# A ternary cross attention with its context kept on chip, bias rows inside the product and scores taken directly

## The chip, the cores and the metric

The kernel runs on one core of a Trainium2 chip. The metric is the device time of one launch in microseconds (us), the median of several runs. TensorE multiplies matrices, VectorE (DVE), ScalarE (ACT) and GpSimd (POOL) do the elementwise work, SyncE (SP) issues the DMAs.

## What is computed

A stack of twelve layers updates 128 latent rows of 256. The change touches the fourth only, `l1x`, a cross attention against 12544 context rows of 192. Every linear map in it has ternary weights and activations rounded to 8 bits with one scale for the whole tensor:

```python
def bitnet_linear(x, W, b):
    w_scale = jnp.maximum(jnp.mean(jnp.abs(W)), 1e-05)
    qW = jnp.sign(W) * (jnp.abs(W) > 0.5 * w_scale)
    i_scale = jnp.maximum(jnp.max(jnp.abs(x)), 1e-08) / 127.0
    qx = jnp.clip(jnp.round(x / i_scale), -128.0, 127.0)
    return qx @ qW.T * (w_scale * i_scale) + b
vis = bitnet_linear(context, W_d2v, b_d2v)              # 192 -> 256
image_embeds = bitnet_linear(vis, W_img, b_img)         # 256 -> 256
fused = bitnet_linear(text, W_txt, b_txt)
for Wa, ba in ((W_att0, b_att0), (W_att1, b_att1)):
    kv = bitnet_linear(image_embeds, Wa, ba)            # 256 -> 128
    k = jnp.concatenate([kv, kv], axis=-1)
    attn = jax.nn.softmax(fused @ k.T / 16, axis=-1)
    fused = fused + 0.1 * attn @ k
h = jax.nn.relu(bitnet_linear(concat([fused, mean(image_embeds)]), W_f1, b_f1))
return bitnet_linear(h, W_f2, b_f2)
```

Because the scale of an activation is a maximum over all of it, the rounding of `vis` can begin only when all of `vis` has been seen, and that of `image_embeds` only when all of that has been seen.

## The kernel before

Each engine runs its own program in order; they meet at semaphores. `S.link` issues an instruction and makes its engine wait for its end; `S.at(engine, step)` is the semaphore value of a named step of another engine. The context is cut into 28 chunks of 448 rows, held transposed (channels on partitions). `slots(engine, (fn, lag), ...)` writes a software pipeline over the chunks: in slot s it calls each function for chunk s + lag, in the order given.

**Entry** (`l1x_dve`, L1517 to L1541). VectorE sums the absolute values of the seven weight matrices, GpSimd adds over the partitions, VectorE makes all seven ternary (L1536 compares, L1537 compares and subtracts), writes the ones into `KV`, and `scale_of` derives the context's rounding factor from its maximum.

**Pass one, "vis"**. SyncE loads a chunk into one of two f32 buffers `b1`, `b2` (L1319, L1320); the next load of a buffer waits for the cast. VectorE multiplies by the factor and adds MAGIC, 1.5 x 2^23, which rounds (L1545, L1546); ScalarE subtracts MAGIC and writes bf16 (L1334, L1335); TensorE forms `vis` in four products, two of them with 64 rows (`mm`, L205); ScalarE scales and adds the bias (L1345); VectorE takes the absolute maximum of the chunk (L1564) and merges it into a running one (L1567).

**Pass two, "img"**. The context is loaded, rounded, cast (now on VectorE, L1577, L1578) and multiplied again; ScalarE scales (L1345), VectorE rounds `vis` (L1555), ScalarE casts it into `qs` on chip (L1353), TensorE forms `image_embeds` in four products, ScalarE scales it and sums it over the chunk (L1363), VectorE takes the maximum (L1564).

**Pass three, "quant"**. TensorE forms `image_embeds` again from `qs`, ScalarE scales it, VectorE rounds it (L1555) and casts it over `qs` (L1584).

**Text**. Maximum, rounding, transpose and product of the 128 text rows, then the first query `fhT` (L1597 to L1614).

**Twice scores and softmax**. Per chunk TensorE forms `kv` transposed, ScalarE scales it and adds the bias (L1383), TensorE multiplies it in f32 by the query, ScalarE copies the scores (L1388), VectorE takes the running maximum (L1618, L1621). Then, per 896 rows, ScalarE takes exponents (L1394), TensorE transposes them (L194), forms `kv` again and sums (L1489).

**Tail**. Mean of `image_embeds`, the feed-forward's two products, and the residual.

Weights of a layer are loaded by one DMA each (L2273) while an earlier layer runs; the l1x load is issued after the loads of the layer before.

Of the kernel before, what the change touches and what calls it, by code (L numbers as in the profile page):

```python
# [25 lines left out]
def columns(sizes):  # L26

    at, out = 0, {}
    for name, n in sizes:
# [11 lines left out]
            ("b_d2v", 2), ("b_img", 2), ("b_txt", 256), ("b_att0", 1), ("b_att1", 1), ("r_att0", 128),  # L41
            ("r_att1", 128), ("b_f1", 1024), ("b_f2", 256)],
# [74 lines left out]
def program(nc, d, upto, known, found):  # L117
    ctx = ExitStack()
    with ctx:
# [1096 lines left out]
        tern_all = wa[:, TERN:TERN + 4096].bitcast(BF16)  # L1216

        def tern(name):
            a, k, n = TW[name]
            return tern_all[:, a:a + k * n].rearrange("p (k n) -> p k n", k=k)  # L1220

        qs = bigb[:, 0:2 * NKV].rearrange("p (c n) -> p c n", c=2)
        Sst = big[:, NKV:2 * NKV]

        b1, b2 = area(NKV, 2, CHUNK), area(NKV + 896, 2, CHUNK)
        q1, q2 = area(NKV + 1792, 2, CHUNK, dt=BF16), area(NKV + 2240, 2, CHUNK, dt=BF16)
        vis = [area(NKV + 2688 + 896 * u, 2, CHUNK) for u in range(2)]
        img = [area(NKV + 4480 + 896 * u, 2, CHUNK) for u in range(2)]

        wsp = wb[:, 0:8192]  # L1230
        kvT = wsp[:, 0:896].rearrange("p (u n) -> p u n", u=2)
        Pb, PTb = wsp[:, 896:1792], [wsp[:, 1792:2688], wsp[:, 6416:7312]]
        PT_AT = (0, 5 * 512)
        KV = wsp[:, 2688:2688 + 7 * 129].rearrange("p (t n) -> p t n", t=7)
        fus = wsp[:, 3600:4112]
        fh = wsp[:, 4112:4240]
        fhT = wsp[:, 4240:4368]
        fq = wsp[:, 4368:5392]
        fqT = wsp[:, 5392:6416].bitcast(BF16)[:, 0:1024]
        isum = sb("isum", [128, 2 * CHUNKS])  # L1240
        wsc = sb("wsc", [128, 24])
# [4 lines left out]
        bit_in = [sem(f"l1x_chunk_loaded{i}") for i in range(2)]  # L1246
# [9 lines left out]
        STAGE_BASE = {("img", x): CHUNKS for x in ("ctx_rounded", "ctx_cast", "vis_product", "vis_out", "max_taken")}  # L1256
        STAGE_BASE |= {("quant", x): CHUNKS for x in ("img_product", "img_out", "vis_rounded", "features_cast")}
        STAGE_BASE |= {("kv1", x): CHUNKS for x in ("kv_product", "kv_out", "score_product", "score_out", "score_max")}
        stage_sem = {x: sem("l1x_" + x) for x in ("ctx_rounded", "ctx_cast", "vis_product", "vis_out", "max_taken",
                                                   "vis_rounded", "features_cast", "img_product", "img_out",  # L1260
                                                   "kv_product", "kv_out", "score_product", "score_out", "score_max")}
        max_found = sem("l1x_max_found")

        def stage(x, p, m):

            return stage_sem[x], m + (1 + STAGE_BASE.get((p, x), 0))

        def slots(engine, *order):

            most = max(lag for _, lag in order)  # L1270

            def slot(s, odd):
                for fn, lag in order:
                    if not isinstance(s, int) or 0 <= s + lag < CHUNKS:
                        fn(s + lag, (odd + lag) % 2)
            for s in range(-most, 2):
                slot(s, s % 2)
            pairs = (CHUNKS - most) // 2
            with engine.Fori(1, pairs) as i:
                slot(i * 2, 0)  # L1280
                slot(i * 2 + 1, 1)
            for s in range(2 * pairs, CHUNKS):
                slot(s, s % 2)

        def later(m):

            return not isinstance(m, int) or m >= 2
# [19 lines left out]
        def per_chunk(engine, fn, start=1, n=CHUNKS):  # L1307
            with engine.Fori(start, n // 2) as i:
                fn(i * 2, 0, False)
                fn(i * 2 + 1, 1, False)  # L1310

        def l1x_sp():
            for p, base in (("vis", 0), ("img", CHUNKS)):
                def load(m, u, first):
                    if not first:
                        sp.wait_ge(*stage("ctx_cast", p, m - 2))
                    elif base:
                        sp.wait_ge(*stage("ctx_cast", "vis", CHUNKS - 1))
                    sp.dma_start(b1[:, u, :], ctx_chunk(0, m)).then_inc(bit_in[u], 16)  # L1319
                    sp.dma_start(b2[0:65, u, :], ctx_chunk(1, m)).then_inc(bit_in[u], 16)  # L1320
                if not base:
                    sp.wait_ge(*DVE_S.at("dve", "xn", "l1x"))
                load(0, 0, True)
                load(1, 1, True)
                per_chunk(sp, load)

        def l1x_act(S):
            def ctx_cast(p):
                def do(m, u):

                    act.wait_ge(*stage("ctx_rounded", p, m))
# [77 lines left out]
        def l1x_pe(S):  # L1409
            def vis_product(p):  # L1410
                def do(m, u):
                    pe.wait_ge(*stage("ctx_cast", p, m))
                    if later(m):
                        pe.wait_ge(*stage("vis_out", p, m - 2))
# [1131 lines left out]
```

## Time and profile before

| | |
|---|---|
| median of 3 runs | 3350.98 us (3346.77 to 3352.37) |
| the profiled execution | 3353.05 us |
| its span, first to last instruction | 3350.9 us |
| mean granted TensorE clock | 0.863 |
| TensorE, VectorE, ScalarE, GpSimd busy | 2587.1, 1784.4, 1670.0, 496.8 us |

The span exceeds every engine's busy time because twelve layers run one after another with different limits. So a view by stretch is needed for a change to one layer: for each stretch it gives the busy time of each engine, the granted clock of TensorE as a share of 2.4 GHz, and the DMA's share and rate. A group by line gives the count and the mean duration of like instructions, and what ended the idle time before them. Successive instructions of one engine overlap a little, so a step is better priced from start to start in the timeline where it shows both.

### The profile page before, as it was taken

What the parts mean: (1) busy time and instruction counts of PE and PEld (TensorE: products, weight loads), DVE (VectorE), ACT (ScalarE), POOL (GpSimd) and SP (SyncE); (2) the same over time, 40 slices, a digit from 0 to 9 for tenths busy, and PEclk for the clock granted to TensorE, in tenths of its full rate; (3) what the DMA queues carried; (4) which work ended last, traced back from release to release, by engine and by line L of the source; (5) the groups of instructions that cost most, each with busy time, mean ns of one, the idle gap of its engine ahead of it and who ended that gap; (6) DMA issues with size and microseconds to landing.
All of it is one profiled execution on the core that took longest, in us unless ns stands there. A gap on an engine that the chain in (4) does not pass through costs nothing.

```text
span 3350.9 us, 57782 instructions
## 1 busy us (share of the span) xinstructions
PE 2587.1 (77%) x21227; PEld 1569.3 (47%) x21228; DVE 1784.4 (53%) x2379; ACT 1670.0 (50%) x2178; POOL 496.8 (15%) x346
## 2 busy tenths in 40 slices
PE   5887994847779730588799999999983777899456
PEld 2334553711236630333477776777763333555335
DVE  6997674277663356599622222222225899100553
ACT  4886890057776300011266666666630677797000
POOL 2220000000000007000133333333310221000000
PEclk8998996755689855699999999999985999999778
DMA  4648871633100026111122222222202454775232
GB/s 153 192 158 194 202 177 52 241 89 90 50 0 0 3 86 190 49 42 45 48 72 71 71 71 67 71 71 71 71 19 101 146 168 145 154 150 137 45 75 89
DMA packets 203537, 329.00 MB, mean 98 GB/s; under 512 B 49860, under 2 KB 147352, under 8 KB 202152
## 3 DMA queue, kind: packets, MB, share of 16 engines
q1 hardware_dynamic: 198312, 310.76, 33.2%
q0 software_dynamic: 5120, 16.78, 1.8%
q8 instruction: 73, 1.20, 0.2%
q14 instruction: 32, 0.26, 0.0%
HBM read 274.36 MB, written 53.12 MB: 98 GB/s over the span
## 4 chain that ended last, share of the span: by engine, by line
PE 54%; DVE 25%; issue 10%; ACT 5%; DMA 2%; POOL 2%; DVEq 1%; SPq 0%; ACTq 0%; POOLq 0%
PE ps L205 25%; PE ps L876 12%; PE ps L523 5%; PE ps L514 5%; DVE big L578 4%; DVE newmax L953 4%; DVE big L588 3%; PE ps L1489 2%; POOL big L1880 1%; PE ps L194 1%; ACT big L1363 1%; ACT big L431 1%; PE ps L1161 1%; PE ps L2126 1%; DMA big<-in_ctxT 1%
## 5 line engine op out<-in xcount | busy, mean ns | idle before, releaser
L205 PE MATMUL ps<-big 128*128 128x512 f16 (+8 forms) x3708 | 756.2, 352 | 69.3 <-POOL big L696 49.7
L975 DVE TENSOR_TENSOR big<-big 128x1024 f16<-128x1024 f32 x196 | 240.2, 1225 | 587.6 <-ACT big L795 587.6
L205 PEld LDWEIGHTS ps<-big 128*128 128x128 f16 (+3 forms) x3708 | 363.3, 110 | 382.7 <-issue 122.6
L876 PE MATMUL ps<-big 128*128 128x193 f16 x4704 | 424.5, 247 | 0.0
L431 ACT ACTIVATE big<-ps 128x1024 f32<-128x1024 f32 x392 | 400.2, 1024 | 44.6 <-PE ps L514 17.7
L876 PEld LDWEIGHTS ps<-big 128*128 128x128 f16 x4704 | 398.1, 97 | 46.8 <-DVE big L975 0.5
L999 POOL TENSOR_TENSOR big<-big 128x578 f16<-128x578 f32 x196 | 291.3, 1487 | 806.2 <-ACT big L801 806.2
L794 ACT ACTIVATE big<-ps 128x1024 f16<-128x1024 f32 x196 | 200.5, 1023 | 308.2 <-PE ps L205 308.2
L205 PE MATMUL ps<-big,weights_even 128*128 (+5 forms) x620 | 228.2, 476 | 113.5 <-ACT big L1335 49.6
L578 DVE TENSOR_REDUCE big<-ps 128x896 f32 (+1 forms) x224 | 242.9, 1084 | 15.5 <-PE ps L477 11.3
L523 PE MATMUL ps<-big 128*17 128x128 f32 x6272 | 247.1, 275 | 5.1 <-DVE big L640 1.4
L514 PE MATMUL ps<-big 98*128 98x256 f16 x1568 | 239.5, 276 | 2.4 <-ACT big L431 2.4
L398 ACT ACTIVATE big<-ps 128x896 f16<-128x896 f32 x224 | 205.1, 916 | 66.0 <-PE ps L477 35.1
L953 DVE TENSOR_REDUCE newmax<-ps 128x4 f32<-128x1792 f32 x112 | 218.5, 2004 | 4.1 <-PE ps L841 4.1
L205 PEld LDWEIGHTS ps<-big,weights_even 128*128 128x128 bf16 (+3 forms) x620 | 71.1, 118 | 276.6 <-issue 203.1
L795 ACT ACTIVATE big<-ps 128x1024 f32<-128x1024 f32 x196 | 199.9, 1020 | 0.0
L477 PE MATMUL ps<-big 64*128 64x448 f16 x896 | 133.7, 369 | 83.8 <-DVE big L578 72.1
L840 PE MATMUL ps<-big 128*128 128x448 f16 x448 | 161.2, 360 | 33.3 <-DVE newmax L953 27.2
L523 PEld LDWEIGHTS ps<-big 128*17 128x17 f32 x6272 | 137.8, 97 | 89.7 <-issue 71.2
L640 DVE TENSOR_SCALAR big<-big 128x1024 f32<-128x1024 f32 x196 | 133.5, 693 | 73.0 <-ACT big L431 73.0
L514 PEld LDWEIGHTS ps<-big 98*128 98x128 f16 x1568 | 122.4, 98 | 95.8 <-issue 82.2
L588 DVE TENSOR_TENSOR big<-big 128x896 f16<-128x896 f16 x224 | 163.5, 731 | 0.0
(396 smaller groups left out, 2967.0 us busy)
## 6 DMA issues: line engine op xcount, KB each, us to landing
big<-in_ctx_tiles SPq DMA_DIRECT2D x196, 289.0 KB, 2.8
big<-keys_split SPq DMA_DIRECT2D x336, 112.0 KB
values<-big SPq DMA_DIRECT2D x28, 952.0 KB, 6.8
big<-values SPq DMA_DIRECT2D x56, 476.0 KB
keys_split<-big SPq DMA_DIRECT2D x56, 448.0 KB, 3.5
big<-in_ctxT SPq DMA_DIRECT2D x42, 448.0 KB, 6.9
big<-in_ctxR SPq DMA_DIRECT2D x42, 448.0 KB, 5.9
big<-in_ctxT SPq DMA_DIRECT2D x84, 224.0 KB
```

What stands on the lines that cost most here:

```text
L205: last = nc.tensor.matmul(out, a, b, start=(i == 0), stop=(i == len(pairs) - 1))
L398: nc.scalar.activation(heads(copies[:, q % 2, :], 2), ps[:, 2:4, 0:448], ACT.Copy, scale=1.0 / 16).then_inc(set_copied, 1)
L431: nc.scalar.activation(P16[:, k % PR, :], psf[:, k % 2 * 1024:k % 2 * 1024 + 1024], ACT.Exp).then_inc(p16_done, 1)
L514: last = nc.tensor.matmul(ps[:, k % 2 * 2 + k4 // 2, k4 % 2 * 256:k4 % 2 * 256 + 256], KS[0:98, u, k4, n], Qst[0:98, a:a + 256], start=Tru ...
L523: last = nc.tensor.matmul(ps[c:c + 17, 4 + half, j // 4 * 128:j // 4 * 128 + 128], VS[:, (half * BLOCKS + k // PER_BLOCK) % KEYS_RING, a:a ...
L578: nc.vector.tensor_reduce(maxes[:, bass.ds(b * 2 + q // 4, 1), 2 * (q % 4):2 * (q % 4) + 2].rearrange("p o h -> p (o h)"), ps[:, 0:2, 0:44 ...
L588: nc.vector.tensor_tensor(m, m, heads(copies[:, q % 2, :], 2), ALU.max).then_inc(set_folded, 1)
L794: nc.scalar.activation(Ph[:, u, :], src, ACT.Exp).then_inc(ph_done, 1)
L876: last = nc.tensor.matmul(ps[:, 4 + j // 2, j % 2 * 193:j % 2 * 193 + 193], part[:, u, j * 128:j * 128 + 128], src[:, 384:577], start=Fals ...
L953: nc.vector.tensor_reduce(newmax[:, u, 4 * g:4 * g + 4], ps[:, 4 * (g % 2):4 * (g % 2) + 4, 0:CHUNK], AX, ALU.max).then_inc(max_red_done, 1)
L975: nc.vector.tensor_tensor(Pl[:, u, :], P[:, u, :], Ph[:, u, :], ALU.subtract).then_inc(lo_done, 1)
L999: nc.gpsimd.tensor_tensor(parts[:, r, 1, :], packed[:, r, :], parts[:, r, 0, :], ALU.subtract).then_inc(tile_lo, 1)
```

## The change

It rewrites the stages of `l1x`; nothing else in the kernel is touched but the list of its weights and the order of GpSimd's reductions (text first).

- Pass one writes the rounded context, as 16-bit integers, into `qs`, which holds all 12544 rows on chip. Pass two reads it there: the second load, rounding and cast are gone. Four staging buffers replace two.
- The biases of `d2v` and `img` are divided by the product's scale, split in three bf16 parts and placed in three more weight rows (64 to 66). For `vis` the matching rows of `qs` are ones, written once by ScalarE, so the second product has 67 rows; for `image_embeds` there is a third product of 3 rows per bank, against a row block of ones. Nine short VectorE instructions (`bias_rows`) form them, once in the entry, once between passes one and two.
- The maxima of `vis` and `image_embeds` are taken on the unscaled products in PSUM, per chunk into a column of `cmax`, with one reduction at the end.
- Rescale and rounding are one ScalarE copy by one factor (`fac`) and one VectorE step that adds and subtracts MAGIC and writes 16 bits.
- In the entry only d2v, txt and img are made ternary. att0 and att1, and the transposed att0 and att1 that are loaded as well, follow between passes one and two; f1 and f2 follow in 24 pieces of 256 columns inside pass three.
- The text product moves to the entry, the first query between passes two and three.
- Scores: the query is multiplied once by the ternary matrix (`G`, split in two f16 parts), and G by the rounded `image_embeds` directly, eight products per pair of chunks with no `kv` in between. The scale moves into the exponent.

The added lines that matter (the removed ones are in the functions printed above; a line of "..." marks what is left out):

```diff
+        STAGED = 4
+        staged = area(NKV, STAGED * 2 * CHUNK).rearrange("p (r c n) -> p r c n", r=STAGED, c=2)
...
+            def load(m, r):
+                since(sp, ctx_cast, m, STAGED)
+                sp.dma_start(staged[:, r, 0, :], d["ctxT1"][:, at_chunk(m)]).then_inc(bit_in[r], 16)
+                sp.dma_start(staged[0:64, r, 1, :], d["ctxT2"][0:64, at_chunk(m)]).then_inc(bit_in[r], 16)
...
+            def ctx_to_16(m, r):
+                act.wait_ge(ctx_rounded, m + 1)
+                nc.scalar.activation(qs[:, 0, at_chunk(m)], staged[:, r, 0, :], ACT.Copy, bias=-MAGIC)
+                nc.scalar.activation(qs[0:64, 1, at_chunk(m)], staged[0:64, r, 1, :], ACT.Copy, bias=-MAGIC
+                                     ).then_inc(ctx_cast, 1)
+            def vis_out(m, r):
+                act.wait_ge(vis_product, m + 1)
+                since(act, vis_cast, m, STAGED)
+                u = r % 2
+                nc.scalar.activation(staged[:, r, :, :], ps[:, 2 * u:2 * u + 2, 0:CHUNK], ACT.Copy, scale=fac[:, 0:1]
+                                     ).then_inc(vis_scaled, 1)
+            def img_out(m, r):
+                act.wait_ge(img_product, m + 1)
+                since(act, img_cast, m, STAGED)
+                u = r % 2
+                for o in range(2):
+                    last = nc.scalar.activation(staged[:, r, o, :], ps[:, 4 + 2 * u + o, 0:CHUNK], ACT.Copy,
+                                                scale=fac[:, 1:2], accum_out=isum[:, bass.ds(m * 2 + o, 1)])
+                last.then_inc(img_scaled, 1)
...
+            def vis_of(bank, m):
+                for o in range(2):
+                    c = slice(o * 128, o * 128 + 128)
+                    last = mm(ps[:, bank + o, 0:CHUNK], [(tern("d2v")[:, 0, c], qs[:, 0, at_chunk(m)]),
+                                                         (tern("d2v")[0:67, 1, c], qs[0:67, 1, at_chunk(m)])])
+                return last
+            def img_of(bank, m):
+                for o in range(2):
+                    c = slice(o * 128, o * 128 + 128)
+                    last = mm(ps[:, bank + o, 0:CHUNK],
+                              [(tern("img")[:, k, c], qs[:, k, at_chunk(m)]) for k in range(2)]
+                              + [(img_rows[64:67, c], ones3[64:67, :])])
+                return last
...
+            def vis_second(m, r):
+                since(pe, vis_scaled, m, 2)
+                vis_of(2 * (r % 2), m).then_inc(vis_product, 1)
...
+            S.eng.wait_ge(*S.at("dve", "img_rows"))
+            tile_slots(pe, CHUNKS, STAGED, (img_first, 0), (vis_second, 2))
...
+                def scores(j, u):
+                    since(pe, score_out, j, 2, a * PAIRS)
+                    for k in range(2):
+                        last = mm(ps[:, 2 * u + k, 0:CHUNK],
+                                  [(G[:, s, c, :], qf[:, c, bass.ds(j * 896 + k * CHUNK, CHUNK)])
+                                   for s in range(2) for c in range(2)])
+                    last.then_inc(score_done1, 1)
+                tile_slots(pe, PAIRS, 2, (scores, 0))
...
+            def bias_rows(name, dst, step):
+                r = slice(64, 67)
+                j = TNAMES.index(name)
+                S.link(nc.vector.reciprocal(flag[r, 3:4], osc[r, j:j + 1]))
+                S.link(nc.vector.tensor_scalar(b32[r, :], W(l, "r_" + name)[r, :], flag[r, 3:4], None, ALU.mult))
+                S.link(nc.vector.tensor_copy(b16[r, :], b32[r, :]))
+                S.link(nc.vector.tensor_tensor(b32b[r, :], b32[r, :], b16[r, :], ALU.subtract))
+                S.link(nc.vector.tensor_copy(b16b[r, :], b32b[r, :]))
+                S.link(nc.vector.tensor_tensor(b32c[r, :], b32b[r, :], b16b[r, :], ALU.subtract))
+                S.link(nc.vector.tensor_scalar(b32[r, :], b16[r, :], ident[r, 64:65], None, ALU.mult))
+                S.link(nc.vector.scalar_tensor_tensor(b32[r, :], b16b[r, :], ident[r, 65:66], b32[r, :],
+                                                      ALU.mult, ALU.add))
+                S.link(nc.vector.scalar_tensor_tensor(dst, b32c[r, :], ident[r, 66:67], b32[r, :],
+                                                      ALU.mult, ALU.add), step)
+            for name in ("d2v", "txt", "img"):
                 a, k, n = TW[name]
+                ternarise(name, tern_flat(name), wb[:, a:a + k * n])
+            scale_of(S, None, 3, ["txt"], "txt")
             S.link(nc.vector.tensor_copy(red[:, 7:8], cabs[:, 0:1]), "ctx_local")
+            S.link(nc.vector.tensor_copy(tq, xn[:, :]))
+            quantise(S, tq, tq, 3, "txt_q")
             scale_of(S, None, 0, ["d2v"], "ctx")
+            bias_rows("d2v", tern("d2v")[64:67, 1, :], None)
...
+            def rounded(m, r):
+                dve.wait_ge(bit_in[r], (m - r) * 8 + 32)
+                for c, p in ((0, 128), (1, 64)):
+                    last = nc.vector.tensor_scalar(staged[0:p, r, c, :], staged[0:p, r, c, :], inv[0:p, 0:1], MAGIC,
+                                                   ALU.mult, ALU.add)
+                last.then_inc(ctx_rounded, 1)
+            def vis_max(m, r):
+                dve.wait_ge(vis_scored, m + 1)
+                u = r % 2
+                nc.vector.tensor_reduce(cmax[:, bass.ds(m, 1)], ps[:, 2 * u:2 * u + 2, 0:CHUNK],
+                                        mybir.AxisListType.XY, ALU.max, apply_absolute_value=True).then_inc(vis_maxed, 1)
...
             for a in range(2):
+                at, k, n = TW[f"att{a}"]
+                ternarise(f"att{a}", tern_flat(f"att{a}"), wb[:, at:at + k * n])
+                ternarise(f"att{a}", W(l, f"att{a}T"), W(l, f"att{a}T"))
+            scale_of(S, None, 1, ["img"], "vis")
+            S.link(nc.vector.tensor_tensor(fac[:, 0:1], osc[:, 0:1], inv[:, 1:2], ALU.mult), "vis_scale")
+            bias_rows("img", img_rows[64:67, :], "img_rows")
+            def vis_to_16(m, r):
+                dve.wait_ge(vis_scaled, m + 1)
+                nc.vector.tensor_scalar(qs[:, :, at_chunk(m)], staged[:, r, :, :], MAGIC, MAGIC, ALU.add, ALU.subtract
+                                        ).then_inc(vis_cast, 1)
...
+            def query(a):
+                S.link(nc.vector.tensor_tensor(fh, fus[:, 0:128], fus[:, 128:256], ALU.add), f"fh{a}")
                 S.eng.wait_ge(*S.at("pe", f"fhT{a}"))
+                S.link(nc.vector.tensor_copy(fhT, ps[:, 0, 0:128]), f"fhT{a}")
+                S.eng.wait_ge(*S.at("pe", f"G{a}"))
+                src = ps[:, 1, 0:256].rearrange("p (c q) -> p c q", c=2)
+                S.link(nc.vector.tensor_copy(G[:, 0, :, :], src))
+                S.link(nc.vector.tensor_tensor(G[:, 1, :, :], src, G[:, 0, :, :], ALU.subtract), f"G{a}")
+            query(0)
+            scale_of(S, None, 2, ["att0", "att1"], "img")
+            S.link(nc.vector.tensor_scalar(fac[:, 2:4], osc[:, 3:5], 1.0 / 16.0, None, ALU.mult))
+            S.link(nc.vector.tensor_tensor(fac[:, 1:2], osc[:, 1:2], inv[:, 2:3], ALU.mult), "img_scale")
+            def img_to_16(m, r):
+                dve.wait_ge(img_scaled, m + 1)
+                nc.vector.tensor_scalar(qf[:, :, at_chunk(m)], staged[:, r, :, :], MAGIC, MAGIC, ALU.add, ALU.subtract
+                                        ).then_inc(img_cast, 1)
+            def piece(m, r, j):
+                a = m * 256 + TW["f1"][0]
+                src, t_ = wb[:, bass.ds(a, 256)], less[:, r % 2, 0:256]
+                dst = wa[:, TERN:TERN + 4096].bitcast(BF16)[:, bass.ds(a, 256)]
+                nc.vector.tensor_scalar(t_, src, wsc[:, 16 + j:17 + j], None, ALU.is_lt).then_inc(tern_done, 1)
+                dve.wait_ge(tern_done, m * 2 + 1)
+                nc.vector.scalar_tensor_tensor(dst, src, wsc[:, 8 + j:9 + j], t_, ALU.is_gt, ALU.subtract
+                                               ).then_inc(tern_done, 1)
```

## Rows read from the trace of the kernel before

**Rows 1.** Stretches of the layer: length, engines' busy time (instructions), granted clock, DMA.

```profile
662.50:698.30 35.80, 0.69 (x2) 0.29 (x2) 31.23 (x44) 0.00 (x0) 1.42 (x3) 0.52 0.23 82
698.30:775.30 77.00, 56.22 (x112) 11.54 (x112) 55.33 (x112) 63.67 (x112) 0.00 (x0) 0.50 0.42 126
776.70:903.90 127.20, 93.86 (x224) 24.90 (x224) 91.72 (x197) 100.63 (x196) 0.00 (x0) 0.55 0.24 71
905.40:948.80 43.40, 27.88 (x112) 10.70 (x112) 35.69 (x56) 37.41 (x56) 0.00 (x0) 0.93 0.00 0
948.80:955.60 6.80, 1.77 (x5) 0.60 (x5) 3.63 (x14) 0.00 (x0) 0.35 (x1) 0.50 0.00 0
955.60:993.40 37.80, 36.99 (x112) 15.47 (x112) 20.99 (x54) 32.35 (x56) 0.00 (x0) 0.93 0.00 0
993.40:1053.00 59.60, 50.93 (x493) 45.80 (x493) 17.89 (x24) 28.84 (x44) 0.00 (x0) 0.97 0.00 0
```

**Rows 2.** The weight loads: issue time of the layer's own, landing of all.

```profile
L2273 SPq DMA_DIRECT2D weights_odd<-in_w_l1x x1: 412/412/412, 636.5 to 636.5; - x1
...
L2273 SPq DMA_DIRECT2D weights_odd<-in_w_l1f x1: 352/352/352, 1171.5 to 1171.5; - x1
...
DMA to landing us min/median/max: 2.2/9.2/19.9
```

**Rows 3.** Groups of pass one: line, operation, count, busy, mean ns, idle before.

```profile
L1564 DVE TENSOR_REDUCE flag<-big 128x1 f32<-128x896 f32 x28 | 30.1, 1076 | 2.5 <-ACT big L1345 2.5
L1334 ACT ACTIVATE big<-big 128x448 bf16<-128x448 f32 x28 | 16.1, 575 | 54.3 <-DVE big L1546 54.2
...
L1545 DVE TENSOR_SCALAR big<-big,inv 128x448 f32<-128x448 f32 x28 | 12.7, 453 | 18.2 <-DMA big<-in_ctxT 18.1
```

**Rows 4.** Timeline of VectorE in the entry: start, duration, instruction.

```profile
679.44 0.49 DVE L1536 TENSOR_SCALAR big<-weights_odd,wsc 128x512 f32<-128x512 f32 x1
...
683.37 0.35 DVE L1536 TENSOR_SCALAR big<-weights_odd,wsc 128x256 f32<-128x256 f32 x1
683.76 0.48 DVE L1537 SCALAR_TENSOR_TENSOR weights_even<-weights_odd,wsc,big 128x256 bf16<-128x256 f32 x1
...
685.19 2.35 DVE L1536 TENSOR_SCALAR big<-weights_odd,wsc 128x4096 f32<-128x4096 f32 x1
...
696.02 0.81 DVE L1539 MEMSET weights_odd<- 128x903 f32 x1 [0.26 <-DVE weights_even L1537]
...
698.31 0.45 DVE L1545 TENSOR_SCALAR big<-big,inv 128x448 f32<-128x448 f32 x1
698.68 0.44 DVE L1546 TENSOR_SCALAR big<-big,inv 65x448 f32<-65x448 f32 x1
```

**Rows 5.** The page's groups: 896 columns read from PSUM, ScalarE and VectorE.

```profile
L578 DVE TENSOR_REDUCE big<-ps 128x896 f32 (+1 forms) x224 | 242.9, 1084 | 15.5 <-PE ps L477 11.3
...
L398 ACT ACTIVATE big<-ps 128x896 f16<-128x896 f32 x224 | 205.1, 916 | 66.0 <-PE ps L477 35.1
```

**Rows 6.** Timeline of TensorE's weight loads in pass two, one per product.

```profile
784.27 0.15 PEld L205 LDWEIGHTS ps<-big,weights_even 128*128 128x128 bf16 x1 [0.22 <-issue]
784.64 0.15 PEld L205 LDWEIGHTS ps<-big,weights_even 128*128 128x128 bf16 x1 [0.22 <-issue]
...
789.16 0.09 PEld L205 LDWEIGHTS ps<-big,weights_even 64*128 64x128 bf16 x1 [0.20 <-issue]
789.46 0.10 PEld L205 LDWEIGHTS ps<-big,weights_even 128*128 128x128 bf16 x1 [0.20 <-issue]
```

**Rows 7.** Group and timeline row of 66-row products in another layer.

```profile
L205 PE MATMUL ps<-big 66*128 66x512 f16 x122 | 46.6, 382 | 0.0
...
1700.39 2.33 PE L205 MATMUL ps<-big 128*128 128x512 f16 x10
```

**Rows 8.** Groups by line: the cast of pass three, the exponent of the softmax.

```profile
L1584 DVE TENSOR_SCALAR big<-big 128x896 f32 x24 | 15.0, 627 | 3.7 <-DVE big L1555 2.0
...
L1394 ACT ACTIVATE weights_odd<-big,red 128x896 f32 x13 | 13.6, 1042 | 2.3 <-PE ps L194 2.1
```

**Rows 9.** Timeline of TensorE where pass three begins.

```profile
905.45 5.63 PE L205 MATMUL ps<-big,weights_even 128*128 128x448 bf16 x16 [4.47 <-DVE osc L1296]
```

More of the change, by code:

```diff
@@ new lines, in program @@
+        less = area(NKV + 3584, 2, 512)
+        b32, b32b, b32c = (area(NKV + 4608 + 256 * i, 256) for i in range(3))
+        b16, b16b = (area(NKV + 5376 + 128 * i, 256, dt=BF16) for i in range(2))
+        img_rows, ones3 = area(NKV + 5632, 256, dt=BF16), area(NKV + 5760, CHUNK, dt=BF16)
+        wsp = wb[:, 0:8192]
+        tq, tqT = wsp[:, 0:256], wsp[:, 256:384].bitcast(BF16)
+        fus = wsp[:, 512:1024]
+        fh, fhT = wsp[:, 1024:1152], wsp[:, 1152:1280]
+        G = wsp[:, 1280:1536].bitcast(F16).rearrange("p (s c q) -> p s c q", s=2, c=2)
@@ L1262, in program @@
[L1262 to L1283, printed above, removed]
@@ L1285, in later, with since, at_chunk @@
-        def later(m):
-            return not isinstance(m, int) or m >= 2
+        PAIRS = CHUNKS // 2
+        def since(engine, semaphore, m, back, base=0):
+            if not isinstance(m, int) or m >= back:
+                engine.wait_ge(semaphore, m + (base + 1 - back))
+        def at_chunk(m):
+            return bass.ds(m * CHUNK, CHUNK)
         def scale_of(S, col, j, w, tag):
@@ L1305, in reduce_pool @@
             nc.gpsimd.partition_all_reduce(red[:, j:j + 1], src, 128, op).then_inc(*S.sig(tag))
[L1307 to L1310, printed above, removed]
         def l1x_sp():
[L1313 to L1325, printed above, removed]
@@ new lines, in l1x_dve @@
+            f1_pieces, f2_pieces = 16, 8
+            for first, n, j in ((0, f1_pieces, 5), (f1_pieces, f2_pieces, 6)):
+                with dve.Fori(first // STAGED, (first + n) // STAGED) as i:
+                    for r in range(STAGED):
+                        img_to_16(i * STAGED + r, r)
+                        piece(i * STAGED + r, r, j)
+            for m in range(f1_pieces + f2_pieces, CHUNKS):
+                img_to_16(m, m % STAGED)
+            dve.wait_ge(tern_done, 2 * (f1_pieces + f2_pieces))
@@ L1672, in l1x_pool @@
             nc.gpsimd.partition_all_reduce(wsc[:, 8:15], wsc[:, 0:7], 128, ReduceOp.add).then_inc(*S.sig("w"))
-            for j, tag in enumerate(("ctx", "vis", "img", "txt", "cat", "hid")):
+            for j, tag in ((3, "txt"), (0, "ctx"), (1, "vis"), (2, "img"), (4, "cat"), (5, "hid")):
                 reduce_pool(S, j, red[:, 7:8], tag, ReduceOp.max)
@@ L2454, in weights @@
         b = {n: g("L1_xattn_b_" + n) for n in ("d2v", "img", "txt", "att0", "att1", "f1", "f2")}
-        return dict(o, b_d2v=column(b["d2v"]), b_img=column(b["img"]), b_txt=row(b["txt"]), b_att0=column(b["att0"]),
-                    b_att1=column(b["att1"]), r_att0=row(b["att0"]), r_att1=row(b["att1"]), b_f1=row(b["f1"]),
-                    b_f2=row(b["f2"]))
+        return dict(o, r_d2v=row(b["d2v"]), r_img=row(b["img"]), b_txt=row(b["txt"]), r_att0=row(b["att0"]),
+                    r_att1=row(b["att1"]), b_f1=row(b["f1"]), b_f2=row(b["f2"]), att0T=g("L1_xattn_W_att0"),
+                    att1T=g("L1_xattn_W_att1"))
     if layer == "l1a":
```

322 lines of the change are left out of this document (119 added, 203 removed).

## The prediction

> **What bounds the kernel now.** The edit touches one of twelve layers, the ternary cross attention, so I read the busy time by stretch first [rows 1]. With its entry it takes 509 us of the 3350.9 us span, from 662.5 to 1171.5, where its last step frees the weights of the next layer but one [rows 2], and it falls into stages that wait for each other: an entry on VectorE, three passes over the 28 chunks of 448 context rows, a text step, and twice a score stage and a softmax stage. No engine is full in passes one and two: of 77.0 us in pass one ScalarE works 63.7 and VectorE 55.3, and of 127.2 us in pass two 100.6 and 91.7. TensorE runs there at a granted clock of 0.50 and 0.55, its lower level (1.2 GHz), against 0.93 in pass three and in the scores.
>
> The groups by line say why. In pass one VectorE waits 18.1 us for the context DMA [rows 3]: two chunk buffers are refilled only when a chunk is cast, so load, rounding and cast run in series, 77.0 / 28 = 2.75 us per chunk. Pass two makes the chain context, cast, product, rescale, round, cast, product, rescale, maximum for each chunk, 3.65 us of cycle per chunk (127.2 / 28) for work that reads the context again. Pass three is bound by ScalarE (37.4 of 43.4 us), and the scores by TensorE and ScalarE together (37.0 and 32.4 of 37.8).
>
> **The change part by part.** All is summed against the profiled execution's 3353.05 us (span 3350.9 and 2.1 around it), which lies 2.1 us above the median of 3350.98.
>
> Entry. From the first ternary weight to the first chunk is 698.31 - 679.44 = 18.87 us on VectorE alone [rows 4]. The two large matrices and all up to the memset are 696.02 - 685.19 = 10.83 us of that; they go to pass three. The att0 and att1 pairs, each 0.39 + 0.52 by starts, go to the gap before pass two; the memset of 0.81 goes behind pass three. What stays is d2v, txt, img at 1.31 each (3.93), two scale steps (1.14), the text's copy and rounding and the copy of its transpose (1.7), and nine new instructions for the bias rows. These run on three partitions, but a VectorE instruction pays for columns: 256 of them cost 0.35 to 0.48 [rows 4], one column about 0.2; I take 3.6 us for the nine. Sum 10.5, and 0.15 for a maximum and a memset that fill the old wait for GpSimd. Gain 8.2. ScalarE's new fill of 12544 ones (some 11 to 13 us by the slope of its rows, 128x896 in 0.92 [rows 5]) lies in a stretch in which it does nothing [rows 1]. The weight load grows by 0.5 MB: it is issued at 636.5 and takes the longest of all weight loads, 19.9 us, to land [rows 2]; with 22 it lands at 658.5, before the layer begins at 662.5, so it stays hidden.
>
> Pass one. Per chunk VectorE keeps two roundings (0.37 each by starts, 0.45 in duration [rows 3, 4]) and a maximum, now from PSUM over 896 columns: 1.08 [rows 5] against 1.08 from SBUF [rows 3]. The running maximum's 0.16 and its wait go. That is 1.84, and with a register step for the moving column 1.9. ScalarE falls from 2.3 to its two casts (about 1.0). TensorE has four products: at the lower level 0.37 each when the loads of the weights hide [rows 6], 1.5 in all. Products of 64 rows between ones of 128 cost more, 0.30 against 0.19 at the upper level [rows 6]; the new 67-row product should not, as 66-row ones in another layer run 10 in 2.33 us with 128-row ones, 0.22 per 512 columns [rows 7]. Four buffers instead of two halve the 2.75 us of the load loop to 1.4. The DMA share is 0.42 at 126 GB/s [rows 1]; 344 KB in 1.9 us is 181 GB/s, 0.6 of the share. So VectorE becomes the bound: fill 3.7, then 1.1 + 25 x 1.9 + 2 x 1.15 (the first and the last two chunks lack the roundings): 54.7. Gain 22.3 (from 24 at 1.85 to 14 at 2.2 per chunk).
>
> Between one and two. Before, 1.4 us. After, TensorE waits for img_rows, and ahead of it VectorE issues: final maximum and factor 0.42, the text result 0.5, four ternary matrices of 256 columns 3.64, scale and factor 0.8, bias rows 3.6: 8.95. Loss 7.5. Everything behind that wait (all of pass two) is late by it.
>
> Pass two. DMA, context rounding and both context casts go. VectorE: one-step rounding to 16 bits, 0.63 as the cast of the same shape [rows 8], and maximum 1.08: 1.7, with register steps 1.9. ScalarE: one copy of 896 columns with a pointer scale, 0.92 without one [rows 5], 1.04 for the exponent's with one [rows 8]. TensorE: four plus four products of 128 or 67 rows and two of 3 rows. At the upper level eight at 0.19 are 1.52; the 3-row ones are unknown: 0.19 each if they fit in as the 66-row ones do, and with 0.105 for each change of height if they behave as the 64-row ones do. There are two changes per bank, four per chunk, so 1.90 to 2.32. I take 2.32, since three rows are nearer to the 64-row row. TensorE then never rests, so I expect the upper level: 16 products without a gap at 905 took 5.63 us and the clock rose inside them (6.2 us at 0.375 each, 3.3 at 0.19 [rows 9]). Fill 3.7, 28 x 1.58 + 26 x 0.76 = 64, lower level at the start 3, last maximum 1.4: 72. Gain 55 (46 to 65).
>
> Between two and three. Before 1.5; after, maximum 0.42, the query's transpose, G products and four copies (3.3: four VectorE instructions at 0.35 to 0.48 and two trips over TensorE, 0.8 each, as the text step's four trips over other engines leave 6.8 - 3.63 us [rows 1]), scales 1.2: 4.9. Loss 3.4.
>
> Pass three. VectorE: rounding 0.66, and in 24 of 28 chunks a ternary piece of 256 columns at 0.39 + 0.52 [rows 4]: 1.57, with register steps 1.67. TensorE: 6 x 0.19 + 0.44 = 1.58; ScalarE two at 0.67 (37.4 us by 56 [rows 1]) and the reading of their sums, 1.4 to 1.5. Fill 4.2, and 40 + 3 on VectorE, or 28 x 1.58 with 4 of ends on TensorE: 48 against 43.4. Loss 4.6; this is where 10.8 us of entry are half hidden.
>
> Text and scores. The text step of 6.8 us leaves 0.1: gain 6.7. Scores were 39.3 us from first product to the bound of the exponent (37.8 [rows 1] and 1.5). Now 14 pairs of chunks take eight products, 8 x 0.19 = 1.52, over ScalarE's 0.92 and VectorE's 1.08 for 896 columns from SBUF [rows 3]. 14 x 1.54 and a tail of 2.7: 24.3. Gain 15 in the first; in the second 13.9, with 1.5 for a start at the lower level. The second query's G costs 1.5 more. The softmax stages keep their work; the exponent's pointer scale adds about 0.1 x 28 on ScalarE, which is busy 28.8 of 59.6 us there, so nothing.
>
> Sum: -8.2 - 22.3 + 7.5 - 55 + 3.4 + 4.6 - 6.7 - 28.9 + 1.5 = -104.1. From 3353.05 that is 3249; against the median, 3247.
>
> **Two rules beside the rows.** A maximum read from PSUM costs as much as one from SBUF here, 1.08 both [rows 3, 5]. The Trainium skill, VectorE: DVE Perf Modes (The TRN2 errata), has 58 cycles of fixed cost from SBUF and 120 from PSUM; by it the 56 maxima would cost 3.6 us more, an estimate, 1.8 of it in pass one, which they bound. The trace disagrees. The clock rows of passes one and two (0.50, 0.55, [rows 1]) show that work with gaps can stay at the lower level. The Trainium skill, TensorE: Matmul & The Clock Gate (Part 1: The HAM clock gate), says that the throttled state is the default and that activity releases it; the trace agrees. The third rival below is what that would do here.
>
> **Rivals.**
> (a) Three-row products fit in without a change of height. TensorE needs 1.90 in pass two, VectorE's 1.9 and the chain product, copy, rounding (about 2.0) set the cycle: pass two is 8 us shorter, 3239. For it the 66-row row [rows 7], against it the 64-row ones [rows 6].
> (b) VectorE's loops cost more than their instructions: 2.2 per chunk in pass one and 2.0 in pass three add 8 and 8: 3263. For it the register steps and waits that the sum prices at 0.06 to 0.1; against it that VectorE ran its three of pass one back to back.
> (c) TensorE keeps the lower level though it is the bound. Products are 0.375 each, so pass two 10 x 0.375 + 0.42 = 4.17 per chunk, +52 us; pass three 2.67, +31; the scores 3.0 per pair, +39 in both. If in pass two alone: 3299. If in all four stages: 3369, slower than before; it turns the sign once some 104 of these 122 us are lost, that is only if both passes and most of the scores stay low. For it the 0.50 of pass one at 56 of 77 us busy; against it the 0.93 of pass three, where TensorE is less busy than it will be now.
>
> **How the numbers follow.** The forecast, 3247, 0.62; (a) 0.14; (b) 0.15; (c) in one pass 0.06, in all 0.03. Ends of the unknown costs: pass one +8, pass two -10 and +10, pass three -3 and +8, scores -2 and +8. Low 3230; high 3283, which takes in (b) and both of its neighbours and leaves out (c). Within 0.2%, about what a measurement of this kernel can tell from no change, is 0.01, faster 0.96, slower 0.03.
>
> **What would show it.** Right: chunks of pass one every 1.9 us with VectorE above 90% busy, no wait for the DMA; TensorE in pass two without idle time at a clock near 1.0, a cycle of 2.3; pass three 48 us; 1.54 per pair of scores; 9 us between the passes one and two. Wrong: a clock of 0.5 in pass two, VectorE waiting for TensorE in pass one, a start-to-start of 0.19 around the 3-row products (rival a), or other layers that move.

## The result and the profile after

The changed kernel takes 3320.22 us, the median of six runs (3315.47 to 3331.11), beside 3349.14 for the kernel before in the same rounds. The ratio is 0.9918, with an interval of 0.99 to 0.9936: faster by 0.8%, about 29 us, where 104 were forecast. The profiled execution took 3315.47 us, with a span of 3313.7.

The stretches of the layer after (length, busy time of each engine with its instructions, granted TensorE clock, DMA share and GB/s), in the order of [rows 1]:

```profile
662.00:687.20 25.20, 1.35 (x4) 0.58 (x5) 22.13 (x47) 10.65 (x1) 1.75 (x4) 0.50 0.37 127
687.20:738.20 51.00, 46.72 (x114) 14.34 (x114) 48.59 (x85) 28.96 (x56) 0.00 (x0) 0.50 0.55 162
738.20:747.00 8.80, 0.00 (x0) 0.00 (x0) 7.97 (x24) 0.00 (x0) 0.35 (x1) 0.50 0.00 0
747.00:865.70 118.70, 117.11 (x280) 29.40 (x280) 48.13 (x56) 28.21 (x28) 0.00 (x0) 0.50 0.00 0
865.70:870.80 5.10, 1.70 (x5) 1.11 (x5) 2.74 (x12) 0.00 (x0) 0.44 (x1) 0.50 0.00 0
870.80:946.00 75.20, 75.11 (x168) 12.66 (x168) 34.88 (x75) 36.20 (x108) 0.00 (x0) 0.50 0.00 0
948.10:973.60 25.50, 22.89 (x112) 11.29 (x112) 16.21 (x17) 14.12 (x15) 0.00 (x0) 0.94 0.00 0
1033.90:1059.40 25.50, 22.66 (x112) 11.24 (x112) 15.54 (x16) 12.85 (x14) 0.00 (x0) 0.95 0.00 1
```

The fourth and the sixth line are the news. TensorE works 117.11 of 118.70 us in pass two and 75.11 of 75.20 in pass three, and its granted clock is 0.50 throughout, the lower level. VectorE and ScalarE, 91.7 and 100.6 us busy in pass two before [rows 1], are now at 48 and 28: the work did leave them, and TensorE became the bound at half its speed.

| stage, us | before | forecast | after | 128 rows (`e1_rows128`) |
|---|---|---|---|---|
| first ternary weight to first chunk | 18.9 | 10.5 | 10.3 | |
| pass one | 77.0 | 54.7 | 51.0 | |
| gap | 1.4 | 8.95 | 8.8 | 8.8 |
| pass two | 127.2 | 72 | 118.7 | 61.9 |
| gap | 1.5 | 4.9 | 5.1 | 4.5 |
| pass three, to the first score product | 43.4 | 48 | 77.3 | 45.2 |
| text step | 6.8 | 0.1 | 0 | |
| scores, each | 39.3 | 24.3 and 25.8 | 25.7 and 25.5 | |

The weight loads of pass two after (start, duration, partitions x columns of the weights), one for each product (x2 joins two of them in a line), answer to [rows 6]:

```profile
763.98 0.10 PEld L205 LDWEIGHTS ps<-big 3*128 3x128 bf16 x1 [0.73 <-issue]
764.46 0.13 PEld L205 LDWEIGHTS ps<-big,weights_even 128*128 128x128 bf16 x2 [0.38 <-issue]
765.32 0.10 PEld L205 LDWEIGHTS ps<-big 3*128 3x128 bf16 x1 [0.73 <-issue]
765.80 0.13 PEld L205 LDWEIGHTS ps<-big,weights_even 128*128 128x128 bf16 x2 [0.38 <-issue]
766.15 0.15 PEld L205 LDWEIGHTS ps<-big,weights_even 128*128 128x128 bf16 x1 [0.22 <-issue]
766.53 0.15 PEld L205 LDWEIGHTS ps<-big,weights_even 67*128 67x128 bf16 x1 [0.22 <-issue]
```

Starts are 0.37 us apart between products of 128 and 67 rows, and 0.48 on either side of one of 3 rows. That is 0.11 for each change of height, and ten products with four changes take 4.17 us per chunk; pass three, with six and four, takes 2.67.

In pass one VectorE is the bound, as told: it works 48.59 of 51.0 us. Its timeline and its groups there:

```profile
691.90 0.80 DVE L1543 TENSOR_SCALAR big<-big,inv 128x448 f32<-128x448 f32 x2
692.62 1.08 DVE L1550 TENSOR_REDUCE chunk_max<-ps 128x1 f32<-128x896 f32 x1
693.62 0.80 DVE L1543 TENSOR_SCALAR big<-big,inv 128x448 f32<-128x448 f32 x2
```

```profile
L1550 DVE TENSOR_REDUCE chunk_max<-ps 128x896 f32 (+1 forms) x28 | 30.1, 1075 | 2.4 <-PE ps L205 2.4
L1543 DVE TENSOR_SCALAR big<-big,inv 128x448 f32<-128x448 f32 (+1 forms) x56 | 22.1, 435 | 0.0
```

A chunk comes every 1.72 us (691.90 to 693.62), with no wait for a DMA where [rows 3] had 18.1 us. The maximum from PSUM takes 1075 ns, that of [rows 3] from SBUF 1076. TensorE works 46.72 of those 51.0 us, on products of 128 and 67 rows alone, with a short pause in each chunk (four products of 0.37 us in 1.72), and its clock stays at 0.50 there too.

### The profile page after: what moved, and what is told of

Its sections match the earlier page's. It is cut to its first block, busy times and chain, and to the rows that moved or that the text cites. A ratio compares the mean times of both kernels' runs of the same rounds, so it can differ in the third digit from the quotient of the medians.

```text
span 3313.7 us, 56766 instructions
## 1 busy us (share of the span) xinstructions
PE 2612.6 (79%) x21348; PEld 1566.4 (47%) x21348; DVE 1721.0 (52%) x2171; ACT 1537.3 (46%) x1927; POOL 499.1 (15%) x346
## 4 chain that ended last, share of the span: by engine, by line
PE 60%; DVE 24%; issue 9%; ACT 3%; POOL 2%; DMA 1%; DVEq 1%; SPq 0%; ACTq 0%; POOLq 0%
PE ps L205 30%; PE ps L876 12%; PE ps L523 5%; PE ps L514 5%; DVE big L578 4%; DVE newmax L953 4%; DVE big L588 3%; PE ps L1461 2%; POOL big L1893 2%; PE ps L194 1%; ACT big L431 1%; PE ps L1161 1%; PE ps L2139 1%; PE ps L477 1%; DVE big L640 1%
## 5 line engine op out<-in xcount | busy, mean ns | idle before, releaser
L205 PE MATMUL ps<-big 128*128 128x512 f16 (+6 forms) x3820 | 813.9, 356 | 69.6 <-POOL big L696 49.7
L205 PEld LDWEIGHTS ps<-big 128*128 128x128 f16 (+3 forms) x3820 | 372.0, 109 | 463.7 <-issue 202.4
L205 PE MATMUL ps<-big,weights_even 128*128 (+5 forms) x508 | 207.5, 554 | 27.1 <-DVE big L1526 10.0
L841 PE MATMUL ps<-big 65*128 65x448 f16 x448 | 159.9, 357 | 0.0
```

The costliest lines, as they stand in the source:

```text
L205: last = nc.tensor.matmul(out, a, b, start=(i == 0), stop=(i == len(pairs) - 1))
```

## The experiments

The question is why TensorE stays at the lower level with no pause. The products of few rows are new in these two passes, so the first runs change their height alone. "Theory A" is that they hold the clock down; "theory B" that the pause ahead of the pass does. Where no ratio is given, a time is that of a single run; the four runs of the kernel with 128 rows lie up to 5.7 us apart, so smaller differences are read from the stages of the traces.

**128 rows.** The 125 added rows of the weights are zeros.

```diff
-                              + [(img_rows[64:67, c], ones3[64:67, :])])
+                              + [(img_rows[0:128, c], ones3[0:128, :])])
...
-            S.link(nc.vector.memset(ones3[64:67, :], 1.0))
+            S.link(nc.vector.memset(ones3[0:128, :], 1.0))
+            S.link(nc.vector.memset(img_rows[0:128, :], 0.0))
```

> The bias product of image_embeds reads 128 rows instead of 3 (the added rows are zeros in the weights), so every product of passes two and three has 128 or 67 rows; the same numbers come out. Theory A (the short products keep the granted clock at its lower level): clock near 1.0 in both passes, pass two 28 x 1.9 to 2.1 and 5 of ends, 58 to 64 us instead of 118.7, pass three about 48 instead of 77, the kernel about 3320 - 58 - 28 = 3234. Theory B (what keeps it low is how the passes start, after a pause of TensorE, not the short products): clock stays 0.50, only the stops at changes of height go: 3.75 and 2.25 us per chunk, pass two 107, pass three 66, the kernel about 3298.

It took 3228.73 us, 0.9635 of the kernel before (0.9601 to 0.9669). TensorE in stretches (length, busy, granted clock):

```profile
750.00:755.00 5.00, 4.33 (x12) 0.50 0.00 2
755.00:757.00 2.00, 2.00 (x9) 0.68 0.00 0
757.00:811.00 54.00, 52.12 (x263) 1.00 0.00 0
816.00:821.00 5.00, 4.39 (x12) 0.50 0.01 3
821.00:823.00 2.00, 1.70 (x9) 0.97 0.00 0
823.00:859.00 36.00, 31.66 (x149) 1.00 0.00 0
```

TensorE idles 10.0 us ahead of pass two here as it does in the changed kernel, and then the clock rises, 6.0 us into pass two and 4.5 into pass three, and stays. Pass two takes 61.9 us (750.3 to 812.2), pass three 45.2 (816.6 to 861.8). The same product over more rows saves 91 us: theory B falls as far as the pause alone goes.

**No bias product.**

```diff
-                              [(tern("img")[:, k, c], qs[:, k, at_chunk(m)]) for k in range(2)]
-                              + [(img_rows[64:67, c], ones3[64:67, :])])
+                              [(tern("img")[:, k, c], qs[:, k, at_chunk(m)]) for k in range(2)])
```

> Leaves out the bias of image_embeds (no third product; its output lacks that bias), all else as in the changed kernel. Theory A: clock near 1.0, VectorE bounds both passes, 1.8 to 2.0 per chunk in pass two (55 to 60 us), 1.67 in pass three (48), the kernel about 3232. Theory B: clock 0.50, 8 x 0.375 = 3.0 per chunk in pass two (86 us), 1.7 in pass three (50), about 3260.

This kernel leaves out the bias of `image_embeds`. It took 3229.12 us, and both passes reach the upper level here as well. As a time that is no less than with 128 rows, but the traces tell the two apart: from GpSimd's reduction behind pass one to that behind pass two it is 66.6 us (741.5 to 808.1) against 70.8 with 128 rows (741.9 to 812.6). So the third product per bank, at full height, costs some 4 us in pass two.

**64 rows and 32 rows.** As above, with `64:128` and `64:96`.

> The bias product reads 64 rows (64 to 127, the added ones zeros): more rows than 3, but still a change of height before and after each. Theory A1 (too few rows are read): the clock rises, 1.5 to 1.9 + 0.42 = 2.3 us per chunk in pass two, 72 us, the kernel about 3247. Theory A2 (the stop at each change of height holds the clock): 0.50 as before, pass two 118, pass three 77, about 3320.

> The changed kernel with 32 rows in the bias product instead of 3 (the 29 further ones are zeros times ones). With 3 rows the clock stood at 0.50 through pass two, with 64 it rose to 1.00 on the way. If it is the rows that are read, 32 lie between: either TensorE rises as with 64, pass two takes 70 to 80 us and the kernel 3240 to 3255 us, or it stays and the kernel takes 3320. If instead it is the stop of 0.1 us at each change of height, which 32 rows keep as 64 did, this run must be like that with 64 rows, 3249 us.

64 rows took 3248.89 us, 32 rows 3320.55. TensorE with 64 rows, then with 32 rows:

```profile
750.00:757.00 7.00, 6.60 (x17) 0.50 0.00 1
757.00:760.00 3.00, 3.00 (x12) 0.78 0.02 5
760.00:821.00 61.00, 59.26 (x255) 1.00 0.00 0
```

```profile
750.00:869.00 119.00, 117.10 (x280) 0.50 0.00 0
874.00:950.00 76.00, 75.11 (x168) 0.50 0.00 0
```

32 rows behave as 3 do, 64 as 128 do but for the stop. The weight loads with 64 rows, at the upper level:

```profile
800.25 0.09 PEld L205 LDWEIGHTS ps<-big 64*128 64x128 bf16 x1 [0.37 <-issue]
800.55 0.11 PEld L205 LDWEIGHTS ps<-big,weights_even 128*128 128x128 bf16 x2 [0.20 <-issue]
801.03 0.09 PEld L205 LDWEIGHTS ps<-big 64*128 64x128 bf16 x1 [0.37 <-issue]
```

They start 0.30 apart beside a change of height and 0.19 otherwise, so the stop of 0.11 us is there with 64 rows too, and the clock rises all the same: stops alone don't keep it down. What they cost themselves is 28 x 4 x 0.11 = 12 us a pass at most, and 20 us between the two kernels.

**Fewer changes of height.** The two 3-row products of a chunk stand side by side.

```diff
-                    last = mm(ps[:, bank + o, 0:CHUNK],
-                              [(tern("img")[:, k, c], qs[:, k, at_chunk(m)]) for k in range(2)]
-                              + [(img_rows[64:67, c], ones3[64:67, :])])
+                    for k in range(2):
+                        nc.tensor.matmul(ps[:, bank + o, 0:CHUNK], tern("img")[:, k, c], qs[:, k, at_chunk(m)],
+                                         start=(k == 0), stop=False)
+                for o in range(2):
+                    c = slice(o * 128, o * 128 + 128)
+                    last = nc.tensor.matmul(ps[:, bank + o, 0:CHUNK], img_rows[64:67, c], ones3[64:67, :],
+                                            start=False, stop=True)
```

> The changed kernel with the two products of three rows of a chunk put next to each other, behind its four others, in pass two; pass three too. It has two changes of height in a chunk instead of four. If the few rows keep the clock down: 0.50 in both passes, but 0.2 us less per chunk (two stops of 0.105 us), pass two 3.96 and pass three 2.46 per chunk, the kernel 3308 us. If the stops are what keeps it down: the upper level, pass two near 60 to 65 us and the kernel near 3240 us.

3277.10 us: neither number. TensorE:

```profile
755.00:780.00 25.00, 24.60 (x63) 0.50 0.00 1
780.00:785.00 5.00, 5.00 (x18) 0.69 0.00 0
785.00:826.00 41.00, 40.88 (x192) 1.00 0.00 0
831.00:890.00 59.00, 56.59 (x140) 0.50 0.00 0
```

At the lower level a chunk of pass two takes 3.95 us (3.96 expected), yet the clock rises in pass two after some 28 us. It never rises in pass three, where two products of six have 3 rows, not two of ten. So how the 3-row products are placed has a part too. Whether it is the stops that went or that they stand in pairs, this run can't tell: it changed both.

**The level that TensorE brings.** Products of 128 rows that nothing uses fill its idle time: 22, then 50, ahead of pass two.

```diff
+            for _ in range(50):
+                mm(ps[:, 4, 0:CHUNK], [(tern("d2v")[:, 0, 0:128], qs[:, 0, 0:CHUNK])])
             S.eng.wait_ge(*S.at("dve", "img_rows"))
```

> In the 8.8 us in which TensorE waits for the bias rows it now runs 22 products of 128 rows and 448 columns whose result is overwritten (8.3 us at the lower level, less if the clock rises), so pass two begins at the end of an unbroken run. Theory B: pass two then holds the upper level, 72 us, and the kernel is about 3275 (3245 if pass three holds too). Theories A: the clock rises in the burst and falls within pass two, which stays within 5 us of 118; 3315 to 3322.

> The changed kernel with 50 products of 128 rows put in front of pass two, into a part of PSUM that nothing reads before it is written again, so that TensorE comes to pass two without a pause and, as in the run with 22 of them, at the upper level. Theory A (the products of three rows inside the pass bring the level down, whatever it was at its start): pass two falls back to 0.50 and 4.17 us per chunk, the kernel takes 3320 to 3327 us. Theory B (what counts is the level that TensorE brings into the pass): pass two at the upper level, some 72 us, and the kernel 3275 us, or 3245 if pass three keeps it too.

With 22 it took 3325.50 us, with 50 3271.56. TensorE with 22, then with 50:

```profile
745.00:750.00 5.00, 4.90 (x22) 0.86 0.01 3
750.00:755.00 5.00, 0.03 (x1) 0.83 0.00 0
755.00:873.00 118.00, 117.08 (x280) 0.50 0.00 0
```

```profile
750.00:757.00 7.00, 7.00 (x38) 1.00 0.00 0
757.00:762.00 5.00, 3.88 (x17) 1.00 0.00 2
762.00:822.00 60.00, 59.69 (x257) 1.00 0.00 0
828.00:890.00 62.00, 61.67 (x139) 0.50 0.00 0
```

The 22 raised the clock, but it fell again in the 5.07 us of idle time behind them, so this run did not bring the upper level to the pass. The 50 reached to the pass, and there the upper level held for all of pass two with its 3-row products, 2.32 us per chunk; after the next gap it was gone. My theory A as worded, that these products bring the level down, falls: they keep it from rising, and don't pull it down.

**Both passes warmed, with 3 rows.** 40 products ahead of pass two, 8 and 11 around the query ahead of pass three.

> The changed kernel, its bias product with the three rows it has, and products of 128 rows that nothing uses in TensorE's idle time: 40 ahead of pass two, 8 and 11 around the query ahead of pass three. If the level that TensorE brings is kept by a pass, whatever the rows: pass two some 76 us from reduction to reduction as with 50 such products (77.0), pass three, where two products of six read three rows, from 77.3 to some 48, the kernel near 3242 us. If a third of the products with three rows is too much even for a level that is there already, pass three falls back to 2.67 us per chunk and the kernel takes 3270 us.

3293.04 us, 0.9829 of the kernel before (0.9807 to 0.9851). TensorE in stretches, and its timeline ahead of pass two:

```profile
738.00:747.00 9.00, 8.85 (x40) 0.86 0.01 2
747.00:751.00 4.00, 1.92 (x9) 0.97 0.00 0
751.00:755.00 4.00, 4.00 (x11) 0.50 0.01 2
755.00:866.00 111.00, 111.00 (x267) 0.50 0.00 0
866.00:871.00 5.00, 4.41 (x22) 0.91 0.00 0
871.00:916.00 45.00, 43.47 (x166) 1.00 0.00 0
```

```profile
737.71 9.14 PE L205 MATMUL ps<-big,weights_even 128*128 128x448 bf16 x40
747.96 1.70 PE L205 MATMUL ps<-big,weights_even 128*128 128x448 bf16 x8 [1.10 <-DVE big L1532]
750.78 0.93 PE L205 MATMUL ps<-big,weights_even 128*128 128x448 bf16 x2 [1.13 <-DVE big L1576]
```

Each pass was the other way round from the 50-product run. The clock fell in the second of two pauses, 1.10 and 1.13 us, at the start of pass two, and it never came back; with one pause of 1.12 it had held. That the second pause did it is not shown: the unbroken work at the upper level ahead of the pauses was shorter too, 6 us against 10 in the 50-product run. Pass three began at the upper level and kept it, one product in three with 3 rows, in 48.0 us (870.9 to 918.9). The forecast of 3242 missed by pass two, 126.8 us from reduction to reduction for some 76.

**Two other steps undone, on the 128-row kernel.** f1 and f2 made ternary at the entry again, and the load of pass one two buffers ahead.

```diff
+            for name in ("f1", "f2"):
...
+                S.link(nc.vector.tensor_scalar(t_, wb[:, a:a + k * n], wsc[:, 16 + j:17 + j], None, ALU.is_lt))
...
-                        piece(i * STAGED + r, r, j)
```

```diff
-                since(sp, ctx_cast, m, STAGED)
+                since(sp, ctx_cast, m, 2)
```

> e1_rows128 with one part of the change undone: the two weights of the text product's last layers (f1, f2) made ternary ahead of pass one again, none in pass three. The entry rows of the kernel before have 10.8 us for these four instructions, all on the path there, so 10.8 us are lost at the entry. In pass three VectorE, busiest there now at the upper level, loses its pieces: I expect 5 to 9 us back, 3231 to 3235 us in all. If VectorE doesn't bound pass three, nothing comes back: 3239 to 3240 us.

> e1_rows128 with one part undone: in pass one the load of a chunk waits for the chunk two before it, as when only two buffers were there, not for the one STAGED before. The changed kernel's 1.72 us per chunk needs VectorE busy 95% of the time. If the loads' latency bounds pass one with two buffers, it goes back to the 2.4 to 2.75 us per chunk of the kernel before, 19 to 29 us more: 3248 to 3258 us. If not, the gain of pass one came from the instructions taken away alone, and the time stays 3229 us.

The first took 3238.99 us, 10.3 more than the median of 128 rows alone. In the traces the entry, from the reduction of the weights' sums to that of the context's maximum, is 10.6 us longer (18.3 and 7.7), and pass three takes 45.6 us as against 45.2: the pieces cost nothing there, and of the 10.8 us of [rows 4] nearly all is gained by the move (I had expected 5 to 9 back). The second took 3253.34, 24.6 more. VectorE's rounding group of pass one in it says why:

```profile
L1544 DVE TENSOR_SCALAR big<-big,inv 128x448 f32<-128x448 f32 (+1 forms) x56 | 22.5, 445 | 25.1 <-DMA big<-in_ctxT 25.0
```

Pass one takes 76.5 us (690.1 to 766.6), as before the change (77.0 [rows 1]): the work taken away gains nothing there without loads further ahead. Whether those would without the rest wasn't tried.

**Towards a faster kernel.** On the 128-row kernel, the scale of the visual rows goes ahead of the attention weights and bias rows, and the first products of pass two with it; then unused products are put into the gaps as well (28 ahead of pass two, 8 and 11 ahead of pass three).

```diff
+                if isinstance(m, int) and m == 0:
+                    pe.wait_ge(*S.at("dve", "img_rows"))
                 pe.wait_ge(vis_cast, m + 1)
...
-            S.eng.wait_ge(*S.at("dve", "img_rows"))
+            pe.wait_ge(vis_maxed, CHUNKS)
             tile_slots(pe, CHUNKS, STAGED, (img_first, 0), (vis_second, 2))
...
```

> The kernel with 128 rows in the bias product (e1_rows128, 3228.7 us), and in the gap between passes one and two its first steps drawn forward: the scale of the visual rows is worked out ahead of the ternary attention weights and the bias rows, and the first two chunks' products of pass two and their copies out start before these are done. VectorE works in order, so its first rounding of pass two still comes behind the bias rows: what is saved is what lay between these and that rounding, 3 us (the products 1.5 us, the copy 1.1 us and two waits). If TensorE's lower level at the start of the pass then lasts longer instead, nothing is gained. Expected 3225 to 3227 us if the gap is on the path, 3229 if not.

> e9b_early with products of 128 rows that nothing uses put in TensorE's idle time: 28 in the gap ahead of pass two, 8 and 11 around the query ahead of pass three. With 50 such products the changed kernel came to pass two at 1.00 and stayed there; in e1_rows128 TensorE ran the first 5.5 us of pass two and the first 4.5 us of pass three at 0.50. If the level that TensorE brings decides, both passes start at 1.00: in 5.5 us at the lower level it does 15 products of 0.37, 0.19 each at the upper, so up to 2.8 us less in pass two and 2.2 in pass three, 3221 us. If the burst comes too late or holds the first products up, 3226 or more.

3227.12 us (ratio 0.9640, 0.9614 to 0.9666) and 3222.44 (0.9616, 0.9595 to 0.9638). TensorE in the second:

```profile
750.00:809.00 59.00, 56.25 (x284) 1.00 0.00 0
809.00:814.00 5.00, 4.00 (x22) 1.00 0.00 0
814.00:856.00 42.00, 34.78 (x165) 1.00 0.00 0
```

Both passes run at 1.00 from the start, and in the traces the way from the reduction behind pass one to that behind pass two shrinks from 70.8 us (128 rows) over 69.5 to 67.3; the next, to the scores, is 49.1, 49.6 and 47.4. As times of the kernel the intervals of the three overlap, so that the last two steps are a gain is seen in the stages and not shown by the times. All three beat both kernels of this case.

## Why the prediction was wrong

The step that failed is "TensorE then never rests, so I expect the upper level", with which I priced passes two and three. It never rested, and stayed at 0.50: pass two 118.7 for 72, pass three 77.3 for 48, together 76.0 us more than forecast. The evidence I gave for it, 16 products at 905 in which the clock rose [rows 9], were all of 128 rows. That the height of a product could bear on the clock stood nowhere in the prediction: it priced the 3-row products by their stops alone.

Rival (c) had the right prices, 4.17 and 2.67 us per chunk, both met to the hundredth, and pass one at 0.50 as its ground, but no reason why a TensorE that never rests should stay there. Its case in both passes, -104.1 + 52 + 31 = -21, is 3330 against the median (3320 measured), but I gave a time only for one pass and for all four stages, and the range left both out. The scores, whose products all have 128 rows, reached 0.94 and 0.95.

The Trainium skill, TensorE: Matmul & The Clock Gate (Part 1: The HAM clock gate), has activity release the throttled state. By that rule pass two had to rise, and the measurement decides against so simple a reading of it: 117.1 of 118.7 us of work did not, while with 128 rows in the same places it rose after 6.0.

By its other terms:
- Entry 10.3 (10.5; its terms add up to 10.37, with the 0.15 beside them to 10.5, and the gain of 8.2 counts the 0.15 a second time), gaps 8.8 (8.95) and 5.1 (4.9): right. The fill of ones takes 10.65 us on ScalarE, beside VectorE's work.
- Pass one 51.0 (54.7): VectorE bounds it, as told, at 1.72 per chunk and not 1.9; two roundings and the maximum follow each other by 0.72 and 1.00, less than the 1.84 I had summed, and the register steps don't show. Rival (b) is out.
- The height change: four at 0.11, as taken, so rival (a) is out. At the upper level it makes the 2.32 that I forecast: the run with 50 products shows it.
- Pass three: 48.0 at the upper level with 3 rows, 48 forecast. VectorE was one of the two bounds that I had summed; it isn't one: without its pieces the pass is as long with 128 rows.
- Text step 6.8 gained (6.7). Scores 25.7 and 25.5 (24.3 and 25.8): I had given the start at the lower level, 1.5 us, to the second alone, and the first starts there too (0.50 from 948 to 950), where pass three left it.
- The 3.65 us per chunk for pass two before was a slip, as 127.2 / 28 is 4.54; no term of the sum uses it.

From the forecast to the layer: -104.1 + 76.0 - 3.7 (pass one) + 1.1 (scores) = -30.7, and the layer went from 509 to 477.6 us (659.6 to 1137.2), -31.4. The spans differ by 37.2; the other 6 lie outside the layer, 2.9 of them ahead of it (662.5 to 659.6), and no run here traces them to the change. So the 0.8% that was gained is the rest of the forecast after a loss of 76 us: the work taken away came out nearly as summed, and the clock took most of it back.

## What to carry to other kernels

A product of 3 rows is no cheaper than one of 128, costs a stop of 0.11 us at each change of height, and where it stands often among full ones TensorE may never leave its lower level, however busy. Pad such rows with zeros to the height of their neighbours: three lines here, 91 us. And when an edit makes TensorE the bound at 0.50, work out the time at that level as a case of its own, with its own chance.

## What the runs showed of the hardware

- The level depends on what the products look like: 3 and 32 rows kept the clock at 0.50 for 118 us, 64 and 128 rows, the added ones zero, let it rise within 10 and 7 us of the start of pass two. Low rows are not the only way to stay low: in pass one, with 128 and 67 rows alone and TensorE busy 46.7 of 51.0 us, it stays at 0.50 as well.
- It depends on where it starts: a pass that comes in at the upper level keeps it with the same 3-row products (60 us at 1.00 in pass two, 45 in pass three). It was lost in 5.07 us of idle time, and in the second of two pauses of 1.1 us with 1.7 us of products between; one such pause, after longer work, left it. With the 3-row products side by side it rose after 28 us in pass two. What exactly is looked at stays open.
- The stop at a change of height is 0.11 us at both levels (0.37 to 0.48, 0.19 to 0.30), for 3 and 64 rows, and for 32 at the lower level; 67 rows have none. The Trainium skill, TensorEngine Tiling (Array Packing), Key Properties, says that a change of the tiling mode drains TensorE; the trace agrees, if 67 rows count as the full height.
